# An attention and mixture-of-experts kernel: the first step's preparation moved into setup, weight maxima joined by matmuls, the last state update left out, a semaphore of its own for x1

**Profiler page.** The page is one execution under the profiler, slowest core; times in us unless marked ns, Lnnn a source line. Parts: engine busy times, 40 slices in busy tenths (PEclk is TensorE's granted clock), DMA queues, the critical chain, the costliest instruction groups (busy, mean ns, idle before and its releaser), DMA issues. The chain is left out here.

```text
span 1336.2 us, 29371 instructions
## 1 busy us (share of the span) xinstructions
PE 1207.0 (90%) x10802; PEld 816.1 (61%) x10802; DVE 653.3 (49%) x1396; ACT 479.2 (36%) x1039; POOL 499.1 (37%) x437
## 2 busy tenths in 40 slices
PE   1398899989989938999999789999999999999997
PEld 1366676766667626777777544444444467777775
DVE  4667778888888647843333312222222222332333
ACT  3444554555555426232223123333333311111111
POOL 0446556656655520055430122222222133433444
PEclk9699999999999978999999989999999999999999
DMA  5267987787688757333432477888878744344333
GB/s 181 59 174 190 203 234 188 205 221 211 194 218 226 178 151 237 112 96 96 95 95 95 94 169 195 191 189 190 189 192 194 165 144 142 142 143 141 142 142 127
DMA packets 272493, 218.72 MB, mean 164 GB/s; under 512 B 199648, under 2 KB 205920, under 8 KB 272416
## 3 DMA queue, kind: packets, MB, share of 16 engines
q1 hardware_dynamic: 257728, 180.82, 51.0%
q0 software_dynamic: 13008, 35.99, 9.3%
q10 hardware_dynamic: 1680, 0.81, 0.2%
HBM read 116.50 MB, written 56.77 MB: 130 GB/s over the span
## 5 line engine op out<-in xcount | busy, mean ns | idle before, releaser
L1294 PE MATMUL gu<-xT,WG 128*128 128x256 f16 x3072 | 347.6, 274 | 20.4 <-DMA x1s<-x_dram 17.1
L1294 PEld LDWEIGHTS gu<-xT,WG 128*128 128x128 f16 x3072 | 301.4, 98 | 70.1 <-DVE WD L1581 17.4
L1305 PE MATMUL rgu<-WG,raw 128*128 x876 | 214.4, 382 | 13.5 <-issue 12.4
L1275 POOL DMA_INDIRECT raw<-xs_dram,slots x73 | 69.0, 945 | 294.3 <-DMA raw<-raw 236.6
L1720 DVE SCALAR_TENSOR_TENSOR actv<-gu,up_inv,sg 128x512 f32<-128x512 f32 x64 | 48.0, 751 | 252.1 <-ACT sg L1557 251.9
L682 PE MATMUL ring<-hT,qkvT 128*128 128x256 f16 x1024 | 122.9, 277 | 41.8 <-issue 22.8
L1557 ACT ACTIVATE sg<-gu,gate_inv 128x512 f32<-128x512 f32 x64 | 43.9, 686 | 307.9 <-PE gu L1294 307.9
L1312 PE MATMUL yp<-WD,ah 128*128 128x512 f16 x512 | 152.3, 379 | 1.0 <-DVE al L1725 1.0
L1305 PEld LDWEIGHTS rgu<-WG,raw 128*128 128x128 f16 x876 | 86.1, 98 | 102.8 <-issue 17.8
L682 PEld LDWEIGHTS ring<-hT,qkvT 128*128 128x128 f16 x1024 | 99.5, 99 | 58.0 <-issue 38.4
L1788 POOL DMA_INDIRECT raw<-y_dram,gidx x64 | 63.7, 996 | 146.2 <-DVE ys L1701 102.7
(11 more groups left out here) (225 smaller groups left out, 1771.3 us busy)
## 6 DMA issues: line engine op xcount, KB each, us to landing
y_dram<-raw SPq DMA_DIRECT2D x72, 256.0 KB
xl<-in_L_attn_x SPq DMA_DIRECT2D x16, 512.0 KB, 4.1
wraw<-in_L_ffn_w_gate_up SPq DMA_DIRECT2D x16, 512.0 KB, 4.6
xs_dram<-xs SPq DMA_DIRECT2D x16, 512.0 KB, 3.5
xT_dram<-x SPq DMA_DIRECT2D x16, 512.0 KB, 2.7
xr<-in_L_attn_x SPq DMA_DIRECT2D x16, 512.0 KB, 5.5
x_dram<-x SPq DMA_DIRECT2D x32, 256.0 KB, 2.1
xT<-xT_dram SPq DMA_DIRECT2D x16, 512.0 KB, 6.4
```

The source lines that it names most:

```text
L1275: pool.indirect_dma_start(out=xg[:, r % XG], out_offset=None, in_=xs_dram, in_offset=bass.IndirectOffsetOnAxis(ap=slots[:, r, 0:1], axis=0 ...
L1294: ins = pe.matmul(gu[:, h, f * tokens:(f + 1) * tokens].rearrange("p (u t) -> p u t", u=B), w[:, kk, b, a0:a0 + P], x[:, :, a * KT + kk, : ...
L1305: ins = pe.matmul(gu[bank][:], x(kk, a), w[:, 0, kk, b, :], start=(i == 0), stop=(i == len(done) - 1))
```

**Old kernel.**

| | before |
|---|---|
| time, median of 3 | 1345.54 us |
| profiled execution: its time, and its span | 1337.88 us, 1336.2 us |
| TensorE matmuls busy | 1207.0 us (90%) |
| VectorE busy | 653.3 us (49%) |
| GpSimd busy | 499.1 us (37%) |
| ScalarE busy | 479.2 us (36%) |
| granted TensorE clock, mean | 0.976 of full speed |

**Computes.**

```python
xn = _layernorm(x)
# attention: ternary weights, chunked, with a state S carried from chunk to chunk
h = _rmsnorm(xn, qkv_norm_w, eps)
qkv = h @ _weight_quant(qkv_w).T            # weights become -1, 0, 1 by their mean magnitude
def step(S, qkv_c):
    qi, ki, vi = qkv_c
    scores = einsum('bhtd,bhsd,hts->bhts', qi, ki, mask)
    intra = einsum('bhts,bhsd->bhtd', scores, vi)
    cross = einsum('bhtd,ht,bhde->bhte', qi, lam_t, S)
    kv = einsum('bhtd,ht,bhte->bhde', ki, lam_rev, vi)
    return (lam_T * S + kv, scale * (intra + cross))
out = _rmsnorm(_rmsnorm(out, norm_w, 1e-06), proj_norm_w, eps) @ _weight_quant(proj_w).T
# experts
combine = top-2 weights of softmax(xn @ w_gate)
routed = einsum('te,eth->th', combine, expert_outputs)
shared = (silu(g) * u) @ w_sh_down          # g, u = halves of xn @ w_sh_gate_up
return x + out + routed + shared
```

**Change tried.**

- Setup loads the x of step 0 ahead of the weights, x of step 1 behind them. Setup also computes step 0's norm, its product with the norm weights, both float16 halves of it and of xn, and issues their four transposing DMAs. The buffers and semaphores for it live longer.
- GpSimd multiplies the masks in four parts ahead of its reduction over partitions; two low halves follow the reduction. The qkv sum no longer waits for the proj weights, which have a sum of their own.
- SyncE's queue: the transposition of h for the step after next stands at the end of a step, ahead of the store of the second half of x1, and no longer behind the load of x at the start of the next one.
- In the last attention step k is not turned and scaled, and the state is neither decayed nor updated.
- The maxima of the expert weights are joined over the partitions by two small matmuls ahead of the last step's projections, in place of GpSimd's reduction behind them.
- In the experts, x1 has a semaphore of its own; TensorE waits for xT alone.

The diff, cut to its core (`xn_ready` to `hl_ready` are the semaphores of the norm and of the halves):

```diff
-    LAST = ["kTr0", "ot0", "kTr1", "kv0", "ot1", "proj0", "kv1", "proj1"]
+    LAST = ["ot0", "ot1", "proj0", "proj1"]
...
+                sp.dma_start(xl[:, 0], x_steps[0]).then_inc(xl_in[0], 16)
                 for i in range(WPARTS):
                     w, a = (qkv_w, i * DIM) if i < WPARTS - 1 else (proj_w, 0)
                     sp.dma_start(wnat[:, i * KT:(i + 1) * KT],
                                  w[a:a + DIM].rearrange("(n p) c -> p n c", p=P)).then_inc(in_w[i], 16)
-                for n in range(2):
-                    sp.dma_start(xl[:, n], x_steps[n]).then_inc(xl_in[n], 16)
-
-            SMALL = 16 * (1 + HPT + 4)
+                sp.dma_start(xl[:, 1], x_steps[1]).then_inc(xl_in[1], 16)
+
+                for u in range(B):
+                    wait_apart(sp, S["hl_ready"], u + 1, S["sp_passed"])
+                    sp.dma_start_transpose(hT[:, u], hs[:, u].rearrange("p a c -> p (a c)")).then_inc(hT_in[u], 16)
+                for u in range(B):
+                    wait_apart(sp, S["xlow_ready"], u + 1, S["sp_passed"])
+                    sp.dma_start_transpose(x16[:, 0, u], xs[:, u].rearrange("p a c -> p (a c)")).then_inc(xT_in[u], 16)
...
+                act.wait_ge(S["ve_ready"], 1)
+                act.activation(sd[:, 0], ve[:, 0], ACT.Sqrt, scale=X_SCALE ** -2).then_inc(S["sd_ready"], 1)
+                act.wait_ge(S["hv2_ready"], 1)
+                act.activation(hsd[:, 0], hv2[:, 0], ACT.Sqrt).then_inc(S["hsd_ready"], 1)
+                last = QT - KT // 2
+                act.wait_ge(in_w[2], 16)
+                act.activation(low[:, last:QT], wnat[:, last:QT], ACT.Abs, accum_out=asum[:, 3:4]).then_inc(sums_ready, 1)
+                for u in range(B):
+                    act.wait_ge(S["hn_ready"], u + 1)
+                    act.activation(hs[:, u, 0], hn[:, u], ACT.Copy).then_inc(S["hh_ready"], 1)
+                act.wait_ge(in_w[3], 16)
+                act.activation(low[:, QT:], wnat[:, QT:], ACT.Abs, accum_out=asum[:, 4:5]).then_inc(psum_ready, 1)
+                for u in range(B):
+                    act.wait_ge(S["xn_ready"], u + 1)
+                    act.activation(xs[:, u, 0], xn[:, 0, u], ACT.Copy).then_inc(S["xhigh_ready"], 1)
...
+                pool.memset(state[:], 0.0)
+                pool.wait_ge(lam_ready, 1)
+                pool.tensor_scalar(lamq[:], lamq[:], SCALE * P_SCALE, None, ALU.mult)
+                pool.wait_ge(valid_ready, 1)
+                for i in range(0, HEADS, KT):
+                    pool.wait_ge(exp_ready, i + KT)
+                    pool.tensor_tensor(mask[:, i:i + KT], mask[:, i:i + KT], valid[:, None, :].to_broadcast([P, KT, P]),
+                                       ALU.mult)
+                for u in range(B):
+                    pool.wait_ge(S["xn_ready"], u + 1)
+                    pool.wait_ge(hw_ready, 1)
+                    pool.tensor_tensor(hn[:, u], xn[:, 0, u], hw_b[:], ALU.mult).then_inc(S["hn_ready"], 1)
                 pool.wait_ge(gmax_ready, 1)
                 pool.partition_all_reduce(nmax[:, 3:4], gmax[:], P, R_MAX).then_inc(gall_ready, 1)
-                pool.wait_ge(exp_ready, 1)
-                pool.wait_ge(valid_ready, 1)
-                pool.tensor_scalar(lamq[:], lamq[:], SCALE * P_SCALE, None, ALU.mult)
-                pool.tensor_tensor(mask[:], mask[:], valid[:, None, :].to_broadcast([P, HEADS, P]), ALU.mult)
+                pool.wait_ge(tern_ready, WPARTS)
+                for u in range(B):
+                    pool.wait_ge(S["xhigh_ready"], u + 1)
+                    pool.tensor_tensor(xs[:, u, 1], xn[:, 0, u], xs[:, u, 0], ALU.subtract).then_inc(S["xlow_ready"], 1)
...
-                for i in range(1, WPARTS, 2):
-                    v.wait_ge(in_w[i], 16)
-                    v.tensor_reduce(asum[:, i:i + 1], wnat[:, i * KT:(i + 1) * KT], AX.XY, ALU.add,
-                                    apply_absolute_value=True).then_inc(sums_ready, 1)
+                v.wait_ge(s_in, 16)
+                v.tensor_scalar(nsb[:], s_b[:], -1.0, None, ALU.mult)
+                by_row = s_b[:].rearrange("p (g j) -> p j g", j=HPT)
+                for j in range(HPT):
+                    own = slice(HD * j, HD * j + HD)
+                    ins = v.tensor_scalar(nsp[own], by_row[own, j], -1.0, None, ALU.mult)
+                ins.then_inc(neg_ready, 1)
+
+
+                v.wait_ge(xl_in[0], 16)
+                for u in range(B):
+                    v.bn_stats(stats[:, u], xl[:, 0, u]).then_inc(S["stats_ready"], 1)
...
+                v.wait_ge(nw_in, 48)
+                for i, t in enumerate((qnw_b, nw_b, pnw_b)):
+                    ins = v.tensor_reduce(nmax[:, i:i + 1], t[:], AX.X, ALU.max, apply_absolute_value=True)
+                link(ins)
+                link(v.tensor_scalar(nmax[:, 0:3], nmax[:, 0:3], 1e-12, None, ALU.max))
+                v.tensor_copy(nprod[:, 0:1], nmax[:, 0:1])
+                link(v.tensor_tensor(nprod[:, 1:2], nmax[:, 1:2], nmax[:, 2:3], ALU.mult))
+                link(exponent_floor(v, nexp[:, 0:2], nprod[:, 0:2]))
+                link(v.reciprocal(nrec[:, 0:2], nexp[:, 0:2]))
+                v.tensor_scalar(iscales[:], nexp[:, 0:2], 1.0 / H_POW, None, ALU.mult)
+                link(v.tensor_scalar(scales[:, 0:2], nrec[:, 0:2], H_POW, None, ALU.mult))
+                v.tensor_scalar(hw_b[:], qnw_b[:], scales[:, 0:1], 1.0 / X_SCALE, ALU.mult, ALU.mult).then_inc(hw_ready, 1)
+                v.tensor_scalar(pnw_b[:], pnw_b[:], scales[:, 1:2], None, ALU.mult)
+
+                v.wait_ge(in_w[1], 16)
+                abs_sum(1, wnat[:, KT:2 * KT])
+
+                v.wait_ge(S["sd_ready"], 1)
+                v.reciprocal(rstd[:, 0], sd[:, 0]).then_inc(S["rstd_ready"], 1)
+                v.wait_ge(S["rstd_ready"], 1)
+                for u in range(B):
+                    v.tensor_scalar(xn[:, 0, u], xl[:, 0, u], mv[:, 0, u, 0:1], rstd[:, 0, u:u + 1],
+                                    ALU.subtract, ALU.mult).then_inc(S["xn_ready"], 1)
+
+                v.wait_ge(in_w[2], 16)
+                abs_sum(2, wnat[:, 2 * KT:QT - KT // 2])
...
+                    v.wait_ge(S["hh_ready"], u + 1)
+                    v.tensor_tensor(hs[:, u, 1], hn[:, u], hs[:, u, 0], ALU.subtract).then_inc(S["hl_ready"], 1)
+                ternary(1)
+                v.wait_ge(ptot_ready, 1)
+                link(v.tensor_scalar(mean[:, 1:2], ptot[:], 1.0 / (DIM * DIM), 1e-5, ALU.mult, ALU.max))
+                link(v.reciprocal(quant[:, 1:2], mean[:, 1:2]))
+                ternary(2)
+                v.wait_ge(wg_in, 16)
                 v.tensor_reduce(gmax[:], wg[:], AX.XY, ALU.max, apply_absolute_value=True).then_inc(gmax_ready, 1)
-                for i, t in enumerate((qnw_b, nw_b, pnw_b)):
-                    ins = v.tensor_reduce(nmax[:, i:i + 1], t[:], AX.X, ALU.max, apply_absolute_value=True)
-                link(ins)
+                ternary(3)
...
+                pe.matmul(tot[:], ones[:], asum[:, 0:WPARTS], start=True, stop=True).then_inc(tot_ready, 1)
                 for t in range(TILES):
+                    if t == KT:
+                        pe.wait_ge(psum_ready, 1)
+                        pe.matmul(ptot[:], ones[:], asum[:, WPARTS:], start=True, stop=True).then_inc(ptot_ready, 1)
...
-                turn_h(0, 0)
-                turn_x(0, 0)
                 load_weights(0, 0)
                 store_xs(0, 0)
                 store_xT(0, 0)
+                turn_h(0, 1)
...
                 if front:
-                    turn_h(*after(q, par))
                     turn_x(*after(q, par))
                     store_xs(*after(q, par))
...
                 if front:
                     store_xT(*after(q, par))
+                if norm:
+                    turn_h(q + 1, par)
                 store_x1(1, q, par)
...
+            def all_maxima():
+
+                pe.wait_ge(S["top_ready"], 1)
+                pe.wait_ge(sc_free[0], 2 * NCH)
+                pe.matmul(sc[0:4, 0, 0:P], wtop[:], ident[:], start=True, stop=True).then_inc(S["turned_ready"], 1)
+                pe.wait_ge(S["spread_ready"], 1)
+                pe.matmul(sc[:, 1, 0:4], kS[0:4, 0, 0:P], ident[0:4, 0:4], start=True, stop=True).then_inc(S["all_ready"], 1)
...
-                k_turn(0, q, par, st)
+                if front:
+                    k_turn(0, q, par, st)
                 scores(1, q, par)
                 outputs(0, q, par, st)
-                k_turn(1, q, par, st)
+                if front:
+                    k_turn(1, q, par, st)
                 o_back(0, q, par)
-                outer(0, q, par, st)
+                if front:
+                    outer(0, q, par, st)
                 outputs(1, q, par, st)
                 if front:
                     project("q0", *nxt, st)
@@ -786,9 +885,11 @@
                     project("k1", *nxt, st)
                     project("v0", *nxt, st)
                     scores(0, *nxt)
+                else:
```

(177 more changed lines are left out.)

12 lines of the change are left out of this document (removed).

**Forecast.** TensorE was taken as the bound between start, last attention step and hand-over. Gains of 16 + 9 + 0.5 = 25.5 us, less 1.5 us for the queue, gave 1345.5 - 24 = 1321.5 us; forecast 1321 us, range 1313 to 1333 us.

**Outcome.** Faster: a run takes 3.5% less time than it did.

| | before | after |
|---|---|---|
| time, median | 1344.81 us (4 runs, 1339.70 to 1350.52) | 1298.24 us (4 runs, 1295.23 to 1302.27) |
| ratio, 95% interval | | 0.9654 [0.9607, 0.9702] |
| profiled execution: its time, its span | 1337.88 us, 1336.2 us | 1295.23 us, 1293.5 us |

The kernel became 46.6 us faster by the medians and 42.7 us faster by the two profiled spans. The profile of before is itself some 7 us under that kernel's median, that of after 3 us under its own, so differences between the traces are read to about 5 us, and the medians decide.

A forecast was written before the change was run, and what follows sets the result against it.

The forecast's parts named there:

- TensorE is the bound: Between the start, the last attention step and the hand-over to the experts: TensorE limits, and the change takes nothing from it.
- the start: Setup up to the first projection: norm and transpositions run inside setup, so attention begins near 45 us; 16 us gained.
- the reordered queue: DMA-issuing queue: transpositions ahead of the x load may make VectorE wait for x in the first steps; 1.5 us lost.
- Last step and hand-over: Last attention step to first expert matmul: earlier residual without the reduction wait, 9 us; x1's own semaphore, under 0.5 us.
- The rest of the change together: Start, last step and hand-over: 16 + 9 + 0.5 = 25.5 us gained, before 1.5 us is taken back.

**Why the prediction was wrong.**

The forecast was 1321 us (1313 to 1333 us), the measured time 1298.24 us; the direction was right, but the gain was 46.6 us in place of the 24 us foretold, and the time lies outside the range.

- **The main cause of the outcome, missed.** The prediction said that TensorE is the bound between the start and the last step and that the change takes nothing from it there, and it counted the reordered queue as a loss of 1.5 us. In fact moving the transpositions of h ahead of the second store of x1 and the load of x in SyncE's queue is the largest part, 25.3 of the 46.6 us: with that call put back at its old place, and all else of the change kept, the kernel takes 1323.52 us in place of 1298.24 us. Before, TensorE stood idle 22.8 us in the middle steps ahead of the first projection of each but one, because the DMAs that make the transposed h (hT) were issued behind the wait for a residual; after, that idle time is gone. The step that failed is the reading of the profile: the group of these projections had 41.8 us of idle time, I took only the 19.0 us of the first one, and the other 22.8 us, which bore the label "issue" (no releaser in the profile), were waits for a DMA, put at nothing.
- **That TensorE bounds these stretches** was half true: over the 15 middle steps it was busy for 362.9 of 389.9 us. A share of 93% still leaves 27.1 us, more than the start or the hand-over gave; after, 6.9 us of it are left.
- **The start, 16 us: nearly right.** The first projection came 15.1 us earlier, at 46.28 us against 45.3 us foretold. GpSimd's pause behind its reduction was still there, and the block began behind two subtractions and two transpositions, as foretold.
- **Last step and hand-over, 9.5 us: right within 1 us.** From the last step's first matmul to the first expert matmul it became 8.6 us shorter: before, the last step began at 465.84 us and the experts at 505.35 us (39.5 us), after at 429.11 and 460.00 us (30.9 us). The state work left out should give 1 us. The DMAs that transpose the attention output of the last step are issued 0.75 us earlier in the step (12.31 against 13.06 us), but the two matmuls that join the maxima then stand ahead of the projection: it starts 4.65 us after that issue, at the end of those matmuls, where it started 3.99 us after it. So 0.66 of the 0.75 us is lost again. The semaphore of its own for x1 gave 0.36 us (under 0.5 us foretold).
- **The reordered queue as a cost: the wait exists, the cost does not.** The prediction took 1.5 us off for a wait for x. VectorE now waits 9.7 us for x over the middle of attention, but that reaches TensorE little: it is idle for 6.9 us in all the middle steps, and 13 of the 15 take 24.0 to 24.7 us. With the transpositions between the store and the load of x, the load is issued 2.2 us later still (6.82 against 4.62 us into a step); VectorE's wait for it became 36.3 us, the gain of the move was gone, and the kernel took 1328.30 us.
- **The rest of the change together** was forecast at 25.5 us. With the queue in its old order it measured 19.4 us (1323.52 against 1342.95 us). In that trace the start and the hand-over keep their gains of 15.1 and 8.0 us; 5.1 us are lost in the middle steps, where the waits for hT sum to 24.7 us and three steps have a mean granted clock of 0.94, as one has before; and 3.9 us in the experts, whose code is the same but for x1's semaphore, against a profile of before that lies some 7 us under that kernel's median.

What stays open: in the kernel before, with only the transpositions of h moved, the time fell by 14.2 us, not by 25.3 us. Its middle steps shrank by 18.7 us, where they shrank by 27.1 us beside the rest of the change; the experts took 10.4 us longer than in the profile of before, 5.3 us of it in waits for transposed rows, for a reason not found.

**What to carry to other kernels.**

Read the idle time of the costliest TensorE groups and divide it by the number of steps; an unnamed releaser there is a reason to look at one step beside the issuing queue, not to pass on. In a queue that issues DMAs in program order, a DMA whose data is ready belongs ahead of the next entry that waits, for most of its issue then falls into time that the queue would lose anyway (here the entry behind it was issued about 1 us later); and when it is moved, what it pushes back has to be checked for its own deadline, here the load of x. A wait of TensorE can cost more than its length, as the granted clock may fall behind it.

**What the runs showed of the hardware that I had not expected.**

- After a wait of 2.21 us, with the queue in its old order, the granted clock was 0.54 over the next 3.1 us, and 16 matmuls took 3.34 us in place of 1.91 us; after one of 3.47 us, in the kernel before, the projection took 2.52 us, and the clock was 0.73 over it and 0.50 over the 1.9 us behind it. After 2.54 us in another step nothing of it was seen.
- GpSimd pauses in setup behind its reduction over partitions, with no releaser in the profile: 6.83 us before, and 5.93 us after, where another operation follows it, at another place in the program.
- With the load of x issued 2.2 us later in a step (6.82 against 4.62 us, by the transpositions of h put behind the store instead of ahead of it), VectorE's waits for x grew from 9.7 to 36.3 us and the middle steps from 367.9 to 398.2 us.
